# Layer norm of t folded into gate and expert results in the last stage of a Mamba-and-experts kernel

**Profiler page.** One profiled execution on the slowest core, in us unless ns is written; L12 is line 12 of the kernel. 1 busy time (PEld: TensorE's weight loads), 2 busy tenths in 40 slices (PEclk: granted clock), 3 DMA queues, 4 the chain that ended last, 5 costly groups with the idle time before them and its releaser, 6 DMA issues.

```text
span 992.4 us, 15670 instructions
## 1 busy us (share of the span) xinstructions
PE 900.1 (91%) x4658; PEld 697.3 (70%) x4658; DVE 748.6 (75%) x2015; ACT 531.9 (54%) x1037; POOL 461.5 (47%) x533
## 2 busy tenths in 40 slices
PE   4999999897678888867799999999999999999997
PEld 3787888786455555545577787778777877787776
DVE  5687889554688897866587878777877878787875
ACT  2787778767799998974232333333333333233330
POOL 2145678887487888865613343134232440340000
PEclk8999999998789997979899999999999999999999
DMA  5236775466356454633501413104013131040000
GB/s 173 86 89 216 196 198 178 136 134 165 127 141 182 147 160 133 193 108 149 170 25 39 150 42 121 69 21 169 29 45 137 42 145 45 21 169 21 21 7 37
DMA packets 63689, 110.07 MB, mean 111 GB/s; under 512 B 18538, under 2 KB 44436, under 8 KB 60564
## 3 DMA queue, kind: packets, MB, share of 16 engines
q1 hardware_dynamic: 54388, 90.23, 28.7%
q0 software_dynamic: 7168, 18.03, 6.1%
q10 hardware_dynamic: 2080, 1.19, 0.7%
HBM read 61.51 MB, written 47.92 MB: 110 GB/s over the span
## 4 chain that ended last, share of the span: by engine, by line
PE 61%; DVE 10%; DMA 8%; POOL 7%; ACT 7%; issue 5%; another core or an unknown queue 1%; SPq 1%; ACTq 0%; DVEq 0%; POOLq 0%
PE bank L1469 33%; PE bank L1174 5%; PE bank L1405 5%; PE bank L1378 5%; POOL sm L735 4%; DMA res_gate_scratch<-rg 3%; PE bank L1433 2%; DMA bc_scratch<-r 2%; PE bank L1321 1%; ACT dtri L987 1%; DMA score_scratch<-score 1%; PE bank L1185 1%; PE bank L1417 1%; ACT rg L979 1%
## 5 line engine op out<-in xcount | busy, mean ns | idle before, releaser
L804 POOL TENSOR_TENSOR ssm<-ssm,rg 128x512 f32<-128x512 f32 x30 | 35.2, 1195 | 267.9 <-DVE ssm L1958 267.9
L1469 PE MATMUL bank<-wexph,xhl 128*128 128x512 f32 x512 | 145.9, 407 | 7.0 <-DVE xf L2072 7.0
L1469 PE MATMUL bank<-wexph,cr 128*128 128x512 f32 x512 | 143.2, 401 | 0.1
L792 POOL DMA_INDIRECT xtm<-y_scratch,idxu x112 | 109.1, 974 | 61.3 <-issue 30.3
L1469 PEld LDWEIGHTS bank<-wexph,xhl 128*128 128x128 f32 x512 | 94.2, 191 | 30.0 <-DVE xf L2072 9.1
L1469 PEld LDWEIGHTS bank<-wexph,cr 128*128 128x128 f32 x512 | 93.4, 188 | 21.9 <-DVE ysb L2072 1.7
L735 POOL TENSOR_TENSOR sm<-sm,rg 128x512 f32<-128x512 f32 x80 | 101.9, 1274 | 9.3 <-DVE rg L1884 3.2
L979 ACT ACTIVATE rg<-dists,aown 128x512 f32<-128x512 f32 x128 | 82.3, 730 | 4.8 <-POOL sm L735 4.7
L1884 DVE TENSOR_TENSOR rg<-rg,bank 128x512 f32<-128x512 f32 x112 | 72.2, 679 | 16.4 <-PE bank L1321 15.8
L1469 PE MATMUL bank<-wexpl,xhl 128*128 128x512 f32 x256 | 81.5, 400 | 0.0
L2067 DVE SCALAR_TENSOR_TENSOR xf<-bank,soft,xf 128x256 f32<-128x256 f32 x128 | 56.7, 477 | 31.7 <-remote 22.5
(11 more groups left out here) (317 smaller groups left out, 2046.3 us busy)
## 6 DMA issues: line engine op xcount, KB each, us to landing
xin<-in_x SPq DMA_DIRECT2D x16, 1024.0 KB, 6.4
res_gate_scratch<-rg SPq DMA_DIRECT2D x16, 1024.0 KB, 10.8
rg<-res_gate_scratch SPq DMA_DIRECT2D x8, 2048.0 KB
y_scratch<-ysb SPq DMA_DIRECT2D x16, 512.0 KB, 2.6
out<-stage SPq DMA_DIRECT2D x16, 512.0 KB, 2.7
rows_scratch<-stage SPq DMA_DIRECT2D x8, 580.0 KB
bc_scratch<-r SPq DMA_DIRECT2D x16, 288.0 KB
rows_scratch<-xr SPq DMA_DIRECT2D x6, 580.0 KB
```

The lines of the kernel that those rows point to most:

```text
L792: pool.indirect_dma_start(out=xtm[:, t, h * P:(h + 1) * P], out_offset=None, in_=y_d[b // GB].rearrange("q p s c -> (q p s) c"), in_offset ...
L804: pool.tensor_tensor(z[:, k, :], z[:, k, :], rg[:, k, cols], ALU.add).then_inc(z_ready.sem, 1)
L1469: last = pe.matmul(bank[4 + i][:, :], x_[:, k, i * P:(i + 1) * P], w[:, 2 * ep * KC + k:2 * ep * KC + k + KC + 1:KC, :], start=(n + k == 0 ...
```

**Old kernel.**

- median of 3 runs: 992.76 us (992.49 to 994.62)
- profiled execution, its own time: 994.2 us
- its span: 992.4 us
- TensorE (PE) busy, share of the span: 900.1 us, 91%
- its weight loads (PEld): 697.3 us, 70%
- VectorE (DVE): 748.6 us, 75%
- ScalarE (ACT): 531.9 us, 54%
- GpSimd (POOL): 461.5 us, 47%
- share of the chain of waits: PE / DVE / DMA: 61% / 10% / 8%
- of it the expert products (L1469): 33%

**Computes.**

```python
# x: (8, 256, 32, 32); t: (8192, 256) in tokens; float32
x = x + conv(ln_c(x))            # in-projection, selective scan in permuted order, out-projection, silu
t = to_tokens(x)
xn = (t - mean(t)) / sqrt(var(t) + 1e-5)              # per token, over 256 channels
g = softmax(xn @ gate_w + gate_b)                     # 8 experts
w = g * (g >= 0.1);  w = w / sum(w)
out = t + sum_e w[:, e:e+1] * (xn @ expert_w[e] + expert_b[e])
```

**Change tried.** The normalised t is no longer formed. The gate and the experts take t itself, and the norm is applied to their results: the logits get t's mean times the gate's column sums subtracted and are multiplied by 1/deviation, the expert weights are multiplied by 1/deviation, and mean times weight enters the bias product as eight further rows, whose other factor is the negative column sums of the expert weights. Those sums are made once, on TensorE, in the last batch of the first stage. The power -1/2 moves from ScalarE and VectorE to GpSimd. The order of the work in a step is new on TensorE, ScalarE and VectorE, and so is that of the first step's front at the end of the scan; VectorE's first step stands ahead of its loop. Signals, the first front on ScalarE and GpSimd's order of the first gathers are left out of the diff here.

```diff
+        minus_one = sb("minus_one", [P, 4 * E - 1], F32R)
+        gate_sums = sb("gate_sums", [P, E])
+        ones = hs[1][:, :]
...
+            def deviation3(v):
+                pool.wait_ge(stats3.sem, stats3.at(v, 1))
+                pool.tensor_tensor(rstd[:, 0:TPH], mv[:, 0:TPH, 1], root[:, 0:TPH], ALU.pow).then_inc(rstd3.sem, 1)
+
             def front3(b, hf, ahead):
                 z_of(b, hf)
                 if ahead:
                     gather(b + 1, hf)
-
+                deviation3(2 * b + hf)
+
+            deviation3(0)
             z_of(0, 1)
-            for k in range(KC):
-                pool.wait_ge(xn_full[k].sem, xn_full[k].at(0, 1))
             gather(1, 0)
+            deviation3(1)
             gather(1, 1)
...
-            def deviation3(v):
-                act.wait_ge(stats3.sem, stats3.at(v, 1))
-                act.activation(std[:, 0:TPH], mv[:, 0:TPH, 1], ACT.Sqrt).then_inc(std3.sem, 1)
-
-            def x3_high(v, par, banks):
+            def x3_high(v, par):
                 for k in range(KC):
-                    act.wait_ge(xn_full[k].sem, xn_full[k].at(v, 1))
-                    act.activation(x3h[par][:, k, :], bank[banks[k]][:, :], ACT.Copy).then_inc(x3h_ready.sem, 1)
-
-            def gate_exp(v, par):
+                    act.wait_ge(t_ready.sem, t_ready.at(v, k + 1))
+                    act.activation(x3h[par][:, k, :], tcm[:, k, :], ACT.Copy).then_inc(x3h_ready.sem, 1)
+
+            def gate_logits(v):
                 act.wait_ge(m3_full[0].sem, m3_full[0].at(v, 2))
                 act.activation(lgt, bank[2][0:E, :], ACT.Copy).then_inc(m3_free[0].sem, 1)
+
+            def gate_exp(v, par):
...
                 silu_t(v, (2, 3))
+                x3_high(v, par)
                 copy_t(v, par, (0, 1))
-                deviation3(v)
-                x3_high(v, par, (0, 1))
+                gate_logits(v)
                 gate_exp(v, par)
...
+            def expert_sums():
+
+                pe.wait_ge(kbd_zero, 6)
+                pe.wait_ge(wexp_low, WEXP_PARTS)
+                pe.matmul(bank[1][0:2 * E, 0:C], ident[0:E, 0:2 * E], expb[:, :], start=True, stop=False)
+                for e in range(E):
+                    for k in range(KC):
+                        for w in wexp:
+                            last = (e, k) == (E - 1, KC - 1) and w is wexp[1]
+                            pe.matmul(bank[1][0:2 * E, 0:C], minus_one[:, E - 1 - e:3 * E - 1 - e], w[:, e * KC + k, :],
+                                      start=False, stop=last)
+                for k in range(KC):
+                    last = pe.matmul(bank[1][:, C:C + E], ones, gateraw[:, k, :], start=(k == 0), stop=(k == KC - 1))
+                last.then_inc(sums_full, 1)
...
                     sums_of(Chunk(0))
+                    expert_sums()
...
-                if q == CHUNKS - 1:
-                    out_proj(0, FRONT_BANKS)
...
+            def last_body():
+                c, prior = Chunk(CHUNKS - 1), Chunk(CHUNKS - 2)
+                products(c, 0, 1)
+                columns(c)
+                for h in range(HEADS):
+                    y_states(prior, h)
+                products(c, 1, 4)
+                out_proj(0, FRONT_BANKS, 0, 1)
+                products(c, 4, 6)
+                out_proj(0, FRONT_BANKS, 1, 2)
+                products(c, 6, S)
+                for h in range(HEADS):
+                    y_kernel(prior, h)
...
-            def normalised_by_channels(v, xn=xn3, banks=(0, 1)):
-                pe.wait_ge(xn3_ready.sem, xn3_ready.at(v, TPH))
-                for k in range(KC):
-                    pe.wait_ge(t_copied[k].sem, t_copied[k].at(v, 1))
-                    transpose_tiles(bank[banks[k]], lambda i: xn[:, i, k * P:(k + 1) * P]).then_inc(xn_full[k].sem, 1)
...
-            def step3(b, hf, ahead, y_ahead):
+            def step3(b, hf, ahead):
 
 
                 v, par = 2 * b + hf, hf
                 nxt = 1 - par
                 experts(v, par, 2, 4)
                 weights_by_experts(v, par)
+                if ahead:
+                    y_by_channels(b if hf == 0 else b + 1, nxt)
                 experts(v, par, 4, 6)
                 weighted_biases(v)
+                experts(v, par, 6, 9)
                 if ahead:
                     out_proj(v + 1)
-                experts(v, par, 6, 9)
+                experts(v, par, 9, 12)
                 if ahead:
                     t_by_tokens(v + 1)
-                experts(v, par, 9, 14)
-                if ahead:
-                    normalised_by_channels(v + 1)
-                experts(v, par, 14, 16)
+                experts(v, par, 12, 14)
                 if ahead:
                     logits(v + 1, nxt)
-                    experts(v + 1, nxt, 0, 1)
+                experts(v, par, 14, 15)
+                if ahead:
                     logits_by_tokens(v + 1)
-                    experts(v + 1, nxt, 1, 2)
+                experts(v, par, 15, 16)
+                if ahead:
+                    experts(v + 1, nxt, 0, 2)
                 result_by_channels(v, par, ahead)
-                if y_ahead:
-                    y_by_channels(b + 1, hf)
-
-            chunks(body)
+
+            for q in range(CHUNKS - 1):
+                body(q)
+            last_body()
...
             t_by_tokens(0, FRONT_BANKS)
-            for h in range(HEADS):
-                y_states(Chunk(CHUNKS - 1), h)
-            normalised_by_channels(0, xn0, FRONT_BANKS)
+            y_states(Chunk(CHUNKS - 1), 0)
+            for f in range(2):
+                pe.wait_ge(t_copied[f].sem, t_copied[f].at(0, 1))
+            for k in range(KC):
+                pe.wait_ge(x3l_ready[k].sem, x3l_ready[k].at(0, 1))
+            experts(0, 0, 0, 1)
+            y_states(Chunk(CHUNKS - 1), 1)
+            pe.wait_ge(k_ready.sem, k_ready.at(CHUNKS, 0))
+            logits(0, 0)
             y_kernel(Chunk(CHUNKS - 1), 0)
-            logits(0, 0)
-            pe.wait_ge(wexp_low, WEXP_PARTS)
-            experts(0, 0, 0, 1)
             logits_by_tokens(0)
             y_kernel(Chunk(CHUNKS - 1), 1)
             experts(0, 0, 1, 2)
             for h in range(HEADS):
                 pe.wait_ge(y2_used[h].sem, y2_used[h].at(CHUNKS, 0))
-            y_by_channels(0, 1)
             with pe.Fori(0, NB - 1) as b:
-                step3(b, 0, True, True)
-                step3(b, 1, True, True)
-            step3(NB - 1, 0, True, False)
-            step3(NB - 1, 1, False, False)
+                step3(b, 0, True)
+                step3(b, 1, True)
...
+            def bias_rows():
+
+                dve.wait_ge(sums_full, 1)
                 for j in (0, 2):
-                    own.did(dve.tensor_copy(expb3[j * PART:j * PART + E, :], expb[:, :]))
-                own.settle()
-                own.did(dve.tensor_tensor(expb3[PART:PART + E, :], expb[:, :], expb3[0:E, :].bitcast(F32),
-                                          ALU.subtract))
-                own.settle()
-                dve.memset(softs[:, :, :], 0.0).then_inc(consts_ready, 1)
+                    dve.tensor_copy(expb3[j * PART:j * PART + 2 * E, :], bank[1][0:2 * E, 0:C]).then_inc(sums_taken, 1)
+                dve.tensor_copy(gate_sums[:, :], bank[1][:, C:C + E]).then_inc(sums_taken, 1)
+                dve.wait_ge(sums_taken, 3)
+                dve.tensor_tensor(expb3[PART:PART + 2 * E, :], bank[1][0:2 * E, 0:C], expb3[0:2 * E, :].bitcast(F32),
+                                  ALU.subtract).then_inc(sums_taken, 1)
...
+                    bias_rows()
...
+                if q == CHUNKS - 1:
+                    low_part(0, 0)
...
-            def normalise(own, v, par, xn=xn3):
-                dve.wait_ge(std3.sem, std3.at(v, 1))
-                own.did(dve.reciprocal(rstd[:, 0:TPH], std[:, 0:TPH]))
-                own.settle()
-                for i in range(TPH):
-                    dve.tensor_scalar(xn[:, i, :], ttm[par][:, i, :], mv[:, i, 0:1], rstd[:, i:i + 1],
-                                      ALU.subtract, ALU.mult).then_inc(xn3_ready.sem, 1)
-
-            def low_part(v, par, banks=(0, 1)):
+            def shifts(own, par):
+
+                own.did(dve.tensor_tensor(soft[par][:, 1], bc(mv[:, 0:TPH, 0], 2, E), bc(gate_sums[:, :], 1, TPH), ALU.mult))
+
+            def low_part(v, par):
                 for k in range(KC):
                     dve.wait_ge(x3h_ready.sem, x3h_ready.at(v, k + 1))
-                    dve.tensor_tensor(x3l[par][:, k, :], bank[banks[k]][:, :], x3h[par][:, k, :].bitcast(F32),
+                    dve.tensor_tensor(x3l[par][:, k, :], tcm[:, k, :], x3h[par][:, k, :].bitcast(F32),
                                       ALU.subtract).then_inc(x3l_ready[k].sem, 1)
 
             def softmax_in(own, v, par):
                 sf = soft[par]
                 dve.wait_ge(m3_full[1].sem, m3_full[1].at(v, 2))
+                own.settle()
```

(131 more changed lines are left out.)

1 line of the change is left out of this document (removed).

**Predicted.** The prediction took TensorE to set the pace of the last stage, sixteen half-batch steps. From 992.8 us it took 14 for the steps and 6 for the junction, and added 4 for column sums: 977 us, range 968 to 986.

**Outcome.** Change in run time: -2.6%.

The changed kernel takes 968.58 us (median of 10 runs, 965.76 to 970.33) where the kernel before takes 993.78 us beside it (10 runs, 990.79 to 997.87): a ratio of 0.974, with a 95% interval of 0.9719 to 0.976. On the 992.76 us given before, that is 967 us. The profiled execution took 971.1 us, its span is 969.4 us.

A forecast was written before the change was run, and what follows sets the result against it.

The forecast's parts named there:

- term of fifteen equal steps: Last stage, every step but the first: less work for TensorE gives back 0.9 to 1.0 us each, 14 us.
- What bounds the stage, and the mechanism: Last stage: TensorE, busy 59.49 of 60 us, sets the pace; removing eight transposes takes 0.87 us off its chain.
- The new order is tight at the transposed weights: At a step's bias matmuls: TensorE arrives within half a microsecond of the split of the transposed weights, 0.69 us.
- the slow case: Waits in the new order cost TensorE 1.3 us or more each step; kernel near 1000 us; chance of slower 0.05.
- The junction from scan to last stage: Between scan and last stage: loses its normalisation chain and gets a finer order, 6 us less.
- The column sums, 4 us: Last batch of the first stage: some 33 added matmuls of 256 columns on a nearly full TensorE cost 4 us.
- two table loads of ScalarE: Last stage, every step but the first: two table loads removed from ScalarE, which was said to have slack.

**Why the prediction had the way right and the size too small.**

The kernel got faster mainly because each step of the last stage, whose pace TensorE sets, got shorter: a steady step fell from 32.55 to 31.34 us, 0.64 us of it from the folded norm and 0.57 from the new order, which makes 15.7 us in thirteen steps. The first two steps lost another 7.9 us, most of it a wait that hung on the timing of GpSimd's gathers. On the 992.76 us given before, the measured ratio makes 967 us, where 977 us, and 968 at the least, were forecast. The step of the prediction that failed is its term of fifteen equal steps at 0.9 to 1.0 us each, 14 us: it gave the new order nothing and the first two steps nothing of their own, and the steps gave 23.6 us.

- **What bounds the stage, and the mechanism: right.** TensorE was said to set the pace of the last stage, and the eight transposes of the normalised t to cost it their 0.87 us. With such transposes put back alone, the changed kernel's steady step grew from 31.34 to 32.21 us, and the kernel took 985.79 us.
- **0.9 to 1.0 us a step, 14 us: too small, and for a reason that was left out.** The 15.7 us of the steady steps are the main part of the 23.0 us by which the spans differ. With the norm folded but the order of a step left as it was, the step is 31.91 us: fold 0.64, order 0.57. The fold alone gives less than its transposes: the longer softmax on VectorE, with the work behind it, then makes the out-projection wait 0.53 us each step. The prediction treated the new order only as a risk. The order takes an 11 us run through VectorE from between the logits and the out-projection; in exchange the bias matmuls wait 0.44 us, and how the rest of its 0.57 us comes about was not told apart.
- **The new order is tight at the transposed weights: right.** The prediction had TensorE arrive at the bias matmuls within half a microsecond of the low part of the weights. It waits there 14 times, 6.2 us in all, 0.44 us each; the slow case, 1.3 us or more in each step, did not come.
- **The junction from scan to last stage, 6 us: right for the part that was meant, but it stopped too early.** From the last chunk's columns to the first logits the kernel gained 5.5 us. The next two steps gained 7.9 us, and the prediction gave them what any step gets, about 2 us. This is the larger miss. Before, VectorE waited 8.06 us there for no engine, TensorE stood still 6.52 us for it, and then ran 5.3 us at a granted clock of 0.50 (1.2 GHz instead of 2.4). This wait lasted until GpSimd's burst of sixteen gathers ended. With the burst split in two in the kernel before, VectorE waited 2.21 and 0.96 us there and the first step fell by 8.7 us, though later steps lost nearly as much and the kernel took 994.92 us. With the burst moved later in the changed kernel, its second step grew by 9.2 us and the kernel took 975.89 us. In the changed kernel an engine reached such a place (ScalarE, at 500.9 us) only 2 us before the burst's end at 503.0 us, and lost 3.63 us. That part of the gain is one of timing against the gathers: luck, as nothing in the prediction foresaw it.
- **The column sums, 4 us: right at full clock, lost in the total.** In the changed kernel's trace their matmuls take 5.05 us, the first 2.8 us of them at a granted clock of 0.50, after TensorE had waited 3.05 us; where it had not waited and that clock was 1.00 (the kernel with the burst of gathers moved later), they took 3.74 us. With 30 of the 32 matmuls left out, 969.33 us show no difference, since what comes ahead varies by 7 us from trace to trace. The changed kernel reaches the end of the scan 6.1 us later. The stretch that has the sums, up to the first chunk's columns, takes 32.07 us and not 25.37, and starts 0.7 us earlier than before; beyond the sums, the last transfer on its chain of waits took 4.04 us and not 2.66.
- **Another reading that was wrong.** The prediction counted two table loads of ScalarE as gone from each step. A steady step has two where it had three (1.28 us each), so one is gone; no term of the sum hung on it.

In sum, the forecast was -14 - 6 + 4 = -16 us. The spans show -15.7 (thirteen steady steps) - 7.9 (first two) - 5.5 (front of the first step) + 6.1 (up to the last chunk) = -23.0 us.

What stays open is what an engine waits for while the gathers run. The Trainium skill ("Runtime: NRT & Kernel Launch", Instruction fetch mechanics) says that each sequencer fetches its code by DMA in pages, and that a taken branch out of the pages at hand stalls it until the target's page is there. The trace agrees in one point: in the kernel before, these waits come once in each pass through VectorE's loop and on one line, 8.06 us in the first pass and 1.63 to 2.36 us in the six others. In another point it speaks against a fetch. The profile of that kernel lists two DMA queues of the kind "instruction", here over the whole span (queue, kind, packets, MB, share of 16 engines):

```profile
q8 instruction: 23, 0.38, 0.2%
q14 instruction: 30, 0.25, 0.1%
```

During the 8.06 us, from 485.4 to 493.5 us, the only queue with packets is that of the gathers:

```profile
q0 software_dynamic: 222, 0.46, 22.0%
```

From 550 to 930 us, where the six other waits lie, the instruction queues have no packet either. The profile does not say which engine's code the two queues carry, so a fetch of VectorE's code is not shown, and not excluded.

**What to carry to other kernels.**

Where one engine is full, work taken off it is worth its own duration, and what is set free by a new order is a term of its own: follow the longest run through the other engines between two of its products, before and after. Look at the first pass through a loop apart from the steady ones; here it held a third of the gain. And a wait that no engine ends is worth lining up with GpSimd's bursts of gathers, and with the rows of the engines it may depend on, before anything else is blamed.

**What the runs showed of the hardware that was not expected.**

- A wait for no engine, on VectorE or ScalarE, that begins during a burst of indirect gathers can last until the burst is over: in the kernel before, VectorE's ended at 493.51 us for a burst that ended at 492.4, in the changed kernel ScalarE's at 504.54 for 503.0, and with the later gathers both engines' at 508.1 for 505.1. Not every one lasts so long: with the later gathers ScalarE's waits of 5.32 and 5.75 us ended at 493.84 and 500.19 us, in the middle of the burst. Why they last is not shown. Eight gathers take GpSimd about 10 us, at 1.25 us from one to the next.
- After TensorE had stood still for 6.52 us (the kernel before) and 3.03 us (the changed one), its granted clock was 0.50 for the next 5.3 and 2.4 us. In the first of these four matmuls took 2.08 us where they take 1.10 us otherwise. A wait of TensorE costs more than its length:

```profile
485.00:494.00 9.00, 2.92 (x13) 2.02 (x11) 0.94 (x3) 2.48 (x3) 5.66 (x6) 0.78 0.21 55
494.40:499.70 5.30, 5.26 (x12) 4.07 (x13) 4.82 (x18) 0.20 (x1) 0.00 (x0) 0.50 0.00 0
500.00:505.00 5.00, 5.00 (x26) 3.63 (x25) 4.52 (x11) 1.09 (x2) 0.00 (x0) 0.97 0.00 0
```

This is the kernel before (stretch, length, busy time and count of PE, PEld, DVE, ACT and POOL, granted clock, DMA share, GB/s): the wait, the stretch behind it at 0.50, and the clock back.
- The power -1/2 on a 128x4 tile took GpSimd 1.04 us, where ScalarE's root and VectorE's reciprocal of the same size had taken 0.21 and 0.18 us; no engine is recorded as waiting for it, so it cost nothing that the traces show.
